# Units of row maxima placed by reckoned engine clocks, and the high part of the keys made on POOL

### What does this kernel compute?

```python
q = _heads(xn @ q_w + q_b)                      # 256 rows
kv = (context @ kv_w + kv_b).reshape(B, S, 2, H, HD)   # S = 1601
attn = jnp.einsum('bhnd,bhsd->bhns', q, k) * SCALE
attn = jax.nn.softmax(attn, axis=-1)
o = jnp.einsum('bhns,bhsd->bhnd', attn, v)
```

### Which lines change?

`merge_maxima` walks the sorted list with a small model of the clocks of PE, ScalarE and VectorE and of when each bank comes free. An M token whose banks are not free by these clocks is held back while other tokens pass, until the banks are free, more than two are held, or its own Rn comes. Before tokens of certain kinds, an M from up to 11 places further on is put first if the banks are free. Separately, ScalarE writes only kf for the keys, and POOL copies kf to the high part before its other steps; POOL then waits for the earlier stacking DMAs too.

```diff
@@ -345,9 +345,87 @@
 ACT_RING = ("S", "T", "xt", "q", "ctx", "k", "v", "Rt", "ot", "proj", "x2t", "h", "fc2")
 
 
+PE_WORK = {"S": 0.23, "T": 0.23, "V": 0.52, "M": 0.23, "xt": 0.37, "q": 0.6, "ctx": (1.02, 0.63), "k": (1.9, 1.22), "v": (1.98, 1.31), "Rt": 0.25,
+           "o": 0.6, "ot": 0.37, "proj": 0.64, "x2t": 0.43, "h": 1.92, "fc2": 1.98}
+ACT_WORK = {"S": 1.03, "T": 1.03, "oev": 0.39, "xt": 0.39, "q": 0.94, "ctx": (1.02, 0.65), "k": (1.05, 0.7), "v": (1.03, 0.86), "Rt": 0.37,
+            "ot": 0.48, "proj": 0.38, "x2t": 0.59, "h": 1.9, "fc2": 0.38, "tanh": 1.05}
+DVE_WORK = {"M": 1.26, "Rn": 1.15, "ln": 1.0, "ln2": 1.0, "cs": 0.9, "ca": 2.2, "gm": 1.21, "o": 0.65}
+SELF_WORK = 0.5
+LATENCY, SLACK = 0.2, 0.25
+MAX_LATE, MAX_EARLY = 2, 12
+
+
+class Clocks:
+
+    def __init__(self):
+        self.pe = self.act = self.dve = 0.0
+        self.a_free, self.d_free = [0.0] * RING_A, [0.0] * RING_D
+
+    def work(self, table, s, tok):
+        w = table.get(tok[0], 0.0)
+        if tok[0] in ("ctx", "k", "v"):
+            return (w[tok[1]] if s.has_ctx else SELF_WORK) if w else 0.0
+        return w
+
+    def banks_free(self):
+        return max(self.d_free[-RING_D], self.d_free[1 - RING_D])
+
+    def take(self, tok, s):
+        k = tok[0]
+        tail = k == "M" and s.units[tok[2]][0][2] < P
+        if k in ACT_RING:
+            self.pe = max(self.pe, self.a_free[-RING_A])
+        if k == "M":
+            self.pe = max(self.pe, self.banks_free())
+        if k == "o":
+            self.pe = max(self.pe, self.d_free[-RING_D])
+        self.pe += self.work(PE_WORK, s, tok) * (0.4 if tail else 1.0)
+        act, dve = self.work(ACT_WORK, s, tok), self.work(DVE_WORK, s, tok) * (0.45 if tail else 1.0)
+        if act:
+            self.act = (max(self.act, self.pe + LATENCY) if k != "tanh" else self.act) + act
+            if k in ACT_RING:
+                self.a_free.append(self.act)
+        if dve:
+            start = max(self.dve, self.pe + LATENCY) if k in ("M", "o") else self.dve
+            self.dve = start + dve
+            if k == "M":
+                self.d_free += [start + dve / 2, self.dve]
+            if k == "o":
+                self.d_free.append(self.dve)
+
+
+def merge_maxima(prog):
+
+    clocks, out, late, used = Clocks(), [], [], set()
+
+    def put(item):
+        clocks.take(item[0], item[1])
+        out.append(item)
+
+    for n, item in enumerate(prog):
+        if n in used:
+            continue
+        tok, s, i = item
+        if tok[0] == "M":
+            late.append(item)
+        while late and (clocks.banks_free() <= clocks.pe + SLACK or len(late) > MAX_LATE or (tok[0] == "Rn" and any(m[1] is s for m in late))):
+            put(late.pop(0))
+        if tok[0] == "M":
+            continue
+        if tok[0] in ("S", "T", "V", "k", "v", "h", "fc2", "ctx", "q") and not late and clocks.banks_free() <= clocks.pe + SLACK:
+            for m in range(n + 1, min(len(prog), n + 1 + MAX_EARLY)):
+                if m not in used and prog[m][0][0] in ("M", "kq", "Rn"):
+                    if prog[m][0][0] == "M" and prog[m][0][1:] != (0, 0):
+                        used.add(m)
+                        put(prog[m])
+                    break
+        put(item)
+    return out
+
+
 def attention_phase(nc, nm, streams, cols_d, rows_d, ident_d, late_x, fill_late):
 
-    PROG = stage_list(streams, late_x)
+    PROG = merge_maxima(stage_list(streams, late_x))
     na, nd, ns, nv, no, out_before, values_before = {}, {}, {}, {}, {}, {}, {}
     for tok, s, i in PROG:
         if tok[0] in ACT_RING:
@@ -451,7 +529,7 @@
             s.ln_st, s.ln_p, s.x_ln = sem(f"{m}_ln_stats"), sem(f"{m}_ln_small"), sem(f"{m}_x_ln")
             s.c_st, s.c_p, s.c_ln = sem(f"{m}_ctx_stats"), sem(f"{m}_ctx_small"), sem(f"{m}_c_ln")
             s.q_r, s.q_mid, s.q_sp = sem(f"{m}_q_rest"), sem(f"{m}_q_mid"), sem(f"{m}_q_split")
-            s.k_r, s.k_mid, s.k_sp = sem(f"{m}_k_rest"), sem(f"{m}_k_mid"), sem(f"{m}_k_split")
+            s.k_hi, s.k_r, s.k_mid, s.k_sp = sem(f"{m}_k_high"), sem(f"{m}_k_rest"), sem(f"{m}_k_mid"), sem(f"{m}_k_split")
             s.q_st, s.k_st = sem(f"{m}_q_stacked"), sem(f"{m}_k_stacked")
             s.m_neg, s.m_bf, s.m_hl = sem(f"{m}_max_neg"), sem(f"{m}_max_bf"), sem(f"{m}_max_hi_lo")
             s.m_st = [sem(f"{m}_max_stacked0"), sem(f"{m}_max_stacked1")]
@@ -734,8 +812,7 @@
                     act.wait_ge(a_full, N + 1)
                     if i and tok[1] == 0:
                         act.wait_ge(s.k_st, i * 16 * 12)
-                    act.activation(s.kf[:, at:at + width], src[:, 0:width], ACT.Identity, bias=w.bk[:])
-                    act.activation(s.ksp[:, 0, at:at + width], src[:, 0:width], ACT.Identity, bias=w.bk[:]).then_inc(a_free, 1)
+                    act.activation(s.kf[:, at:at + width], src[:, 0:width], ACT.Identity, bias=w.bk[:]).then_inc(a_free, 1)
                 elif k == "v":
                     t0, cnt = s.groups[tok[1]]
                     act.wait_ge(a_full, N + 1)
@@ -831,7 +908,11 @@
                     t0, cnt = s.groups[tok[1]]
                     part = slice(t0 * P, min(s.keys, (t0 + cnt) * P))
                     pool.wait_ge(a_free, a_done(tok, s, i))
+                    if i and tok[1] == 0:
+                        pool.wait_ge(s.k_st, i * 16 * 12)
                     done = len(s.groups) * i + tok[1] + 1
+                    pool.tensor_copy(s.ksp[:, 0, part], s.kf[:, part]).then_inc(s.k_hi, 1)
+                    pool.wait_ge(s.k_hi, done)
                     pool.tensor_tensor(s.kf[:, part], s.kf[:, part], s.ksp[:, 0, part], ALU.subtract).then_inc(s.k_r, 1)
                     pool.wait_ge(s.k_r, done)
                     pool.tensor_copy(s.ksp[:, 1, part], s.kf[:, part]).then_inc(s.k_mid, 1)
```

### What does the profiler show before the change?

The page is one execution under the profiler, slowest core; times in us unless marked ns, Lnnn a source line. Parts: engine busy times, 40 slices in busy tenths (PEclk is TensorE's granted clock), DMA queues, the critical chain, the costliest instruction groups (busy, mean ns, idle before and its releaser), DMA issues.

```text
span 5642.0 us, 123219 instructions
## 1 busy us (share of the span) xinstructions
PE 4780.1 (85%) x47956; PEld 2291.1 (41%) x47956; DVE 4091.3 (73%) x8997; ACT 3681.7 (65%) x5027; POOL 1579.2 (28%) x2211
## 2 busy tenths in 40 slices
PE   4688888888888588867888888888888898888887
PEld 2233433433443367742333333333434343333333
DVE  3588888878878244446888888888778777777774
ACT  1377777777776444424777777777777777777666
POOL 3333343343241100123223223232222323222221
PEclk8699999999999899977999999999999999999998
DMA  2211211211210111111112121111211111111110
GB/s 51 66 47 52 63 44 51 63 44 50 59 38 24 43 32 32 32 28 58 52 50 62 52 64 53 51 55 51 65 52 57 43 54 43 57 40 51 40 45 7
DMA packets 362975, 271.11 MB, mean 48 GB/s; under 512 B 47911, under 2 KB 325002, under 8 KB 362396
## 3 DMA queue, kind: packets, MB, share of 16 engines
q1 hardware_dynamic: 362396, 263.23, 16.3%
HBM read 86.96 MB, written 12.78 MB: 18 GB/s over the span
## 4 chain that ended last, share of the span: by engine, by line
PE 33%; DVE 10%; ACT 7%; issue 4%; POOL 1%; SPq 0%; DMA 0%; ACTq 0%; POOLq 0%
PE pb_obank L940 12%; PE pb_dbank L953 8%; DVE pb_c_maxs L615 7%; ACT pb_probs L694 5%; PE pb_aunit L916 4%; PE pb_aunit L987 2%; PE pb_aunit L994 2%; PE pb_aunit L979 1%; DVE pb_z_maxs L615 1%; PE pb_aunit L1027 1%; PE pb_dbank L1001 1%; PE pb_aunit L1021 1%; PE pb_aunit L970 1%; ACT pb_c_ksp L738 1%; PE pb_aunit L924 0%
## 5 line engine op out<-in xcount | busy, mean ns | idle before, releaser
L615 DVE TENSOR_REDUCE pb_c_maxs<-pb_dbank 128x1 f32<-128x512 f32 (+1 forms) x3584 | 2042.1, 626 | 592.5 <-PE pb_dbank L953 580.4
L694 ACT ACTIVATE pb_probs<-pb_aunit 128x1024 f32<-128x1024 f32 (+1 forms) x1792 | 1756.2, 1025 | 475.8 <-PE pb_aunit L916 378.9
L615 DVE TENSOR_REDUCE pa_c_maxs<-pa_dbank 128x1 f32<-128x512 f32 (+1 forms) x1792 | 1023.6, 625 | 307.9 <-PE pa_dbank L953 304.9
L694 ACT ACTIVATE pa_probs<-pa_aunit 128x1024 f32<-128x1024 f32 (+1 forms) x960 | 945.8, 1025 | 267.2 <-PE pa_aunit L916 185.6
L953 PE MATMUL pb_dbank<-pb_c_kst,pb_c_qst 62*128 62x512 bf16 (+1 forms) x4096 | 897.8, 343 | 153.7 <-DVE pb_c_maxs L615 91.5
L940 PE MATMUL pb_obank<-pb_probs,pb_c_vaug 128*9 128x256 f32 x13312 | 890.7, 382 | 6.0 <-ACT pb_probs L694 5.8
L916 PE MATMUL pb_aunit<-pb_c_qst,pb_c_kst 64*128 64x256 bf16 x6144 | 600.2, 273 | 53.4 <-ACT pb_probs L694 22.0
L953 PEld LDWEIGHTS pb_dbank<-pb_c_kst,pb_c_qst 62*128 62x128 bf16 x4096 | 253.3, 93 | 804.0 <-DVE pb_c_maxs L615 589.8
L953 PE MATMUL pa_dbank<-pa_c_kst,pa_c_qst 62*128 62x512 bf16 (+1 forms) x2048 | 453.3, 347 | 74.7 <-DVE pa_c_maxs L615 36.3
L940 PE MATMUL pa_obank<-pa_probs,pa_c_vaug 128*9 128x256 f32 x6656 | 450.7, 386 | 1.3 <-ACT pa_probs L694 1.2
L940 PEld LDWEIGHTS pb_obank<-pb_probs,pb_c_vaug 128*9 128x9 f32 x13312 | 276.2, 90 | 371.8 <-issue 178.0
(11 more groups left out here) (475 smaller groups left out, 6537.5 us busy)
## 6 DMA issues: line engine op xcount, KB each, us to landing
pb_c_kst<-pb_c_ksp SPq DMA_DIRECT2D x384, 200.1 KB
pa_c_kst<-pa_c_ksp SPq DMA_DIRECT2D x192, 200.1 KB
pb_c_cin<-in_ctx SPq DMA_DIRECT2D x32, 768.0 KB
pa_c_cin<-in_ctx SPq DMA_DIRECT2D x16, 768.0 KB
moe_cin<-in_ctx SPq DMA_DIRECT2D x16, 768.0 KB
pb_c_qst<-pb_c_qsp SPq DMA_DIRECT2D x384, 32.0 KB
pa_z_qst<-pa_z_qsp SPq DMA_DIRECT2D x192, 32.0 KB
pa_z_kst<-pa_z_ksp SPq DMA_DIRECT2D x192, 32.0 KB
```

Of the source, the lines that this page charges most:

```text
L615: dve.tensor_reduce(dst, dbank[N % RING_D][:, 0:cnt * width].rearrange("p (s c) -> p s c", s=cnt), AX.X, ALU.max).then_inc(d_free, 1)
L694: act.activation(probs[u % RING_P][0:rows].rearrange("p a i q -> p (a i q)"), src[0:rows, :], ACT.Exp, scale=HD ** -0.5).then_inc(a_free, 1)
```

### How fast was the old version?

| | us |
|---|---|
| median of 3 runs | 5643.75 (5641.68 to 5644.21) |
| the profiled execution's own time | 5643.74 |
| its span in the profile | 5642.0 |
| PE busy | 4780.1 (85%) |
| VectorE (DVE) busy | 4091.3 (73%) |
| ScalarE (ACT) busy | 3681.7 (65%) |
| POOL busy | 1579.2 (28%) |

### What was expected?

The prediction took TensorE to bound both attention phases, though not full. From 5644 us it took 115 for the order and 30 for the keys, giving 5499, said 5510 for clock drift, range 5400 to 5625.

### What happened to the run time?

Run time went down by 3.7%.

| | us |
|---|---|
| before, median of 4 runs | 5642.72 (5638.64 to 5644.21) |
| after, median of 4 runs | 5431.18 (5426.89 to 5434.70) |
| ratio | 0.9626, 95% interval 0.9609 to 0.9643 |
| the profiled execution of after, its own time and its span | 5426.89, 5425.1 |

The account below looks back on a forecast made before the run.

Parts of the forecast that it names:

- The side and the mechanism: Faster by over 0.2%, chance 0.82; PE and VectorE idle for each other in both attention phases by bunching, not lack of capacity.
- the first term: Reordered units of maxima in pb and pa: 40% of 290 us of PE idle gone for good, 115 us.
- the term of the keys: One ScalarE activation fewer per group of keys: of 52 us of PE waits for it, 30 us counted as gain.
- The 11 us added for drift of the clocks: Drift between reckoned and real clocks costs some, so the sum of 5499 us was raised to 5510.
- at most two units stay held back: In the new order no more than two units stay held back, a reason to take 40% of 290 us.
- The way to the other side: Units ahead of scores starve ScalarE before pb's exponentials: its 475.8 us wait grows by half, 5733 us; slower: chance 0.12.
- The copy that POOL gained: One POOL copy per group of keys, wanted only in the next body; POOL busy 28% of the span, counted as nothing.

### Why was the prediction right, and where its sum was wrong?

The forecast was 5510 us, with a range from 5400 to 5625, and the kernel took 5431.2 us, where before took 5642.7.

**The cause of the gain** is the new order of the units of maxima. That order alone, with ScalarE still reading the keys' bank twice, took 5502.9 us against 5643.0 (the median of the runs of before taken with it), 140 us less. VectorE's idle before its reductions of stream c fell by it from 900.4 to 666.5 us (591.8 with the whole change), and PE's own waits for these reductions from 192.4 to 138.8 us (133.0). The granted clock is no rival: 0.957 to 0.962 with the order alone, 0.956 to 0.962 before. That not every earlier place will do is shown by the kernel that put units ahead with the clocks ignored: 5897.1 us. Whether a short fixed lead would do as well as the reckoned clocks isn't shown.

**The side and the mechanism held, but the sum of the first term was in part luck.** The prediction said that PE and VectorE idle for each other by bunching and not for lack of capacity. VectorE ran the same instructions (4091 and 4123 us busy) in a shorter span, so it was not the limit. The term for the order was 115 us, 40% of 290 us of PE idle before units, taken as gone for good. Alone the order brought 140, but in another way. PE's idle before those units fell from 290 to 157 us, yet part of it came back before other work, and PE's idle in all fell by only 63 us. The other 78.5 us came out of PE's "busy" time, which the prediction didn't count. With the whole change it was 113 us of idle and 104 of busy time.

A likely reason is that more matmuls of units have other matmuls right behind them that overlap their ends. In the kernel that ignored the clocks the lone ones count 0.38 to 0.39 us each, and the same count of units was busy 979.8 us in phase pb, not 780.5, with the same mean duration. The Trainium skill, "TensorE: Matmul & The Clock Gate", section "Single matmul latency", has (398 + N) / 2.4 ns for a single bf16 matmul of N columns with a contraction of 128 at the higher clock. An estimate from it for 512 columns is 379 ns. The trace agrees with 0.38 to 0.39 us, with a contraction of 62, though the profile models where a matmul ends. The Trainium skill, "Perfetto Trace Analysis", section "Identifying the Most-Contended Engine", warns that the busy share of matmuls is a poor measure of how close a kernel is to its limit, because pipelined instructions look smaller in the trace. The trace agrees: the same 47956 matmuls were busy 4780 us before and 4676 after.

**The step that failed is the term of the keys and the way it was added.** The prediction took 30 us for the read that ScalarE no longer makes, independent of the order. Alone that part brought nothing measurable (5642.1 us, ratio 1.0001): PE's wait for the read fell by 33 us, but its waits for VectorE's reductions rose by 25. Its granted clock was a little lower than that of before (0.954 to 0.957 against 0.956 to 0.962), which by an estimate from its own executions may hide up to 15 us, still not 30. On top of the new order it brought 71.7 us (5502.9 to 5431.2). Of these some 24 us came with the fit of the clocks: with the two reads kept and reckoned as two, the kernel took 5478.5 us. The executions of these two kernels don't overlap (5496.0 to 5516.7 and 5474.7 to 5491.6), but lie close, so the 24 is less sure than the rest. The other 47 us agree with PE's direct waits for ScalarE's last read of the keys, 67.3 us with two reads and 21.6 with one. The granted clock, on average 0.005 higher in the whole change, may have a few us of it. That these waits are the cause rests on this agreement alone; in the old order the same waits shrank and no time was gained. The sum of 145 us was thus short of 211.5 by 25 us in the first term and 42 in the second. The 11 us added for drift of the clocks can't be checked: no run measures the drift of the whole change. That a wrong reckoning costs time is shown by the 24 us.

**That at most two units stay held back was beside the point.** The prediction gave it as a reason why only 40% of PE's idle before units would go. Putting units ahead, with nothing held back, took 5427.9 us, the same as the whole change; holding back alone took 5472.3, both with the shorter key stage. As the two gains don't add, early and late moves mend mostly the same bunching. Why early ones do it better stays open. Their trace has the fewest waits of PE for the reductions (70.6 us in all), but the whole change took the same time with 133.0 us of them, and holding back alone 41 us more with 143.7.

**The way to the other side didn't come about.** It was that units put ahead of scores starve ScalarE. ScalarE's idle before the exponentials of phase pb fell instead, from 475.8 to 380.4 us. With the clocks ignored that idle rose to 537.8 us, and the kernel was 255 us slower than before. But VectorE's idle before its reductions of stream c rose more, from 900.4 to 1091.6 us, and PE's waits for them from 192.4 to 277.0, so starving ScalarE isn't shown to be what made it slow.

**The copy that POOL gained, which the prediction put at nothing, cost nothing that shows.** POOL is busy 1673 us instead of 1579, 31% of the span. The copy wasn't tried by itself.

### What carries over to other kernels?

When two engines idle for each other over a short ring of banks, try placing the work by when the bank comes free and not by equal shares of a body (here 140 us of 5643), and keep the reckoned durations in step with the code: a stage that was off by one read cost some 24 us of 5500. A shorter stage can be worth nothing in one order and 70 us in another, so time such parts together as well as apart. Don't size a gain from PE's idle rows alone: over half of what the order brought came out of time booked as busy, and kernels of the same time had 70.6 and 133.0 us of waits.

### What did the runs show that was not expected?

- Removing 81 us of ScalarE's work and 33 us of PE's direct waits in the old order changed the time by at most 0.1%; PE's waits for VectorE's banks rose by 25 us.
- The same 4096 matmuls of phase pb were "busy" 780.5 us in the new order, 897.8 in the old one and 979.8 with the clocks ignored, with means of 343 to 344 ns. The number of key reads hardly matters to this (778.1 us in the new order with two, 901.8 in the old one with one, at 344 and 345 ns).
- Putting units ahead, with none held back, brought the whole gain.
